# The second weight of a ternary FFN: its total and its rounding moved behind the first blocks of matmuls, its stores moved to another queue

**Profile.** One profiled execution on the slowest core, in us unless ns is written; L12 is line 12 of the kernel. 1 busy time (PEld: TensorE's weight loads), 2 busy tenths in 40 slices (PEclk: granted clock), 3 DMA queues, 4 the chain that ended last, 5 costly groups with the idle time before them and its releaser, 6 DMA issues. The chain is left out here.

```text
span 6778.7 us, 47991 instructions; the slowest of 8 cores (6736.8 to 6778.7 us)
## 1 busy us (share of the span) xinstructions
PE 3904.0 (58%) x16586; PEld 1774.0 (26%) x16586; DVE 2105.1 (31%) x3626; ACT 1333.9 (20%) x2162; POOL 170.5 (3%) x299
## 2 busy tenths in 40 slices
PE   2121200577645663767667768768454687784666
PEld 1010100233322231234234224224222233332333
DVE  5756678300001110344353353353111111111222
ACT  3333300122200000332332322322000111110000
POOL 0000012000010001000000000000000000001000
PEclk6555555788877886756756756757677798997888
DMA  2121256322253224010110110100434301106332
GB/s 78 44 87 53 77 166 219 111 62 63 86 186 124 95 92 113 25 38 1 38 38 1 38 38 1 38 25 1 124 124 127 77 32 62 62 32 180 112 112 99
DMA packets 297864, 521.96 MB, mean 77 GB/s; under 512 B 12928, under 2 KB 176800, under 8 KB 296608
## 3 DMA queue, kind: packets, MB, share of 16 engines
q1 hardware_dynamic: 247936, 343.96, 15.5%
q0 software_dynamic: 49696, 174.94, 9.1%
HBM read 358.18 MB, written 192.94 MB: 81 GB/s over the span
## 5 line engine op out<-in xcount | busy, mean ns | idle before, releaser
L785 PE MATMUL s_ps_r<-s_h1b,s_wT 128*128 128x512 bf16 x2048 | 459.9, 389 | 317.7 <-DMA s_h1b<-h 317.7
L662 PE MATMUL s_ps_r<-s_xnb,s_wT 128*128 128x512 bf16 x2048 | 460.7, 389 | 260.8 <-DMA s_xnb<-xnbf 260.8
L1696 PE MATMUL s_ps_g<-s_xb,s_wg 128*128 128x512 bf16 x1536 | 376.3, 389 | 235.1 <-DVE s_xb L1671 142.9
L1812 PE MATMUL s_ps_r<-s_hgb,s_wT 128*128 128x512 bf16 x1536 | 348.7, 391 | 225.2 <-DMA s_hgb<-hgT 158.6
L767 DVE TENSOR_TENSOR s_gb<-s_s0b,s_gb 128x512 f32<-128x512 f32 x64 | 44.3, 692 | 1289.4 <-ACT s_gb L805 1289.4
L279 PE MATMUL s_ps_tr<-s_idf,s_xtok 128*128 128x128 f32 x256 | 60.2, 413 | 596.9 <-DMA s_xtok<-x 501.7
L1702 PE MATMUL s_ps_u<-s_xb,s_wu 128*128 128x512 bf16 x1536 | 369.4, 384 | 0.0
L1582 PE MATMUL s_ps_r<-s_yb,s_wT 128*128 128x512 bf16 x1024 | 241.2, 401 | 198.5 <-DMA s_xnb<-xn1T 146.5
L785 PEld LDWEIGHTS s_ps_r<-s_h1b,s_wT 128*128 128x128 bf16 x2048 | 203.8, 100 | 573.8 <-issue 343.6
L662 PEld LDWEIGHTS s_ps_r<-s_xnb,s_wT 128*128 128x128 bf16 x2048 | 204.1, 100 | 517.0 <-issue 287.3
L1678 DVE TENSOR_TENSOR s_hg<-s_sg,s_ps_u 128x512 bf16<-128x512 bf16 x192 | 132.1, 688 | 613.1 <-PE s_ps_u L1702 613.1
(11 more groups left out here) (273 smaller groups left out, 5357.6 us busy)
## 6 DMA issues: line engine op xcount, KB each, us to landing
s_wf<-W1T POOLq DMA_DIRECT2D x64, 512.0 KB, 5.0
s_wf<-W2T POOLq DMA_DIRECT2D x64, 512.0 KB, 4.7
h<-s_h1s SPq DMA_DIRECT2D x8, 4096.0 KB, 15.5
s_h1b<-h SPq DMA_DIRECT2D x8, 4096.0 KB, 34.8
hgT<-s_hg SPq DMA_DIRECT2D x8, 3072.0 KB, 11.4
s_hgb<-hgT SPq DMA_DIRECT2D x8, 3072.0 KB, 20.3
s_xtok<-x SPq DMA_DIRECT2D x32, 512.0 KB, 8.9
xT<-s_dX SPq DMA_DIRECT2D x64, 256.0 KB, 3.3
```

What stands on the lines that cost most here:

```text
L662: S.inc(t.matmul(ps[:], wT[dc][:, ft * 128:(ft + 1) * 128], xnb[b % 2][:, dc * 512:(dc + 1) * 512], start=(dc == 0), stop=(dc == 7)), "t", ...
L785: S.inc(t.matmul(ps[:], wT[fc][:, do * 128:(do + 1) * 128], h1b[b % 2][:, fc * 512:(fc + 1) * 512], start=(fc == 0), stop=(fc == 31)), "t" ...
L1696: S.inc(t.matmul(ps_g[ft % 3][:], wg[dc][:, ft * 128:(ft + 1) * 128], xb[:, dc * 512:(dc + 1) * 512], start=(dc == 0), stop=(dc == 7)), "t ...
L1812: S.inc(t.matmul(ps[:], wT[fc][:, do * 128:(do + 1) * 128], hgb[b % 2][:, fc * 512:(fc + 1) * 512], start=(fc == 0), stop=(fc == 23)), "t" ...
```

**Timings so far.**

- time, median of 2 runs: 6888.55 us (6783.24 to 6993.87)
- the profiled execution, its own time: 6780.21 us
- span of its slowest core: 6778.7 us
- PE busy: 3904.0 us (58%)
- DVE busy: 2105.1 us (31%)
- ACT busy: 1333.9 us (20%)
- mean DMA share of stage 2's block loop, 1326 to 1775 us: 0.19 to 0.21

**Computes.**

```python
def _L0_ffn_ref(x, W1, b1, W2, b2):
    def _ternary(w):
        scale = jnp.maximum(jnp.mean(jnp.abs(w)), 1e-08)
        w_t = jnp.clip(jnp.round(w / scale), -1.0, 1.0)
        return w + jax.lax.stop_gradient(w_t - w)
    h = jnp.einsum('bsd,fd->bsf', x, _ternary(W1)) + b1
    h = jax.nn.gelu(h, approximate=False)
    out = jnp.einsum('bsf,df->bsd', h, _ternary(W2)) + b2
    return out

x = L0_attn_x
xn = _layernorm(x, axis=-1)
s = _L0_attn_ref(xn, ...)
g = _silu(_L0_ffn_ref(xn, L0_ffn_W1, L0_ffn_b1, L0_ffn_W2, L0_ffn_b2))
x = x + s * g
# layer 1 follows: layernorm, a state-space block, a gated FFN
```

**Patch.** The W2t stores are issued by GpSimd, each two tiles behind the load it follows, in place of SyncE. The two small matmuls of W2's total stand in TensorE's program ahead of block 3 and of block 4 of the loop, in place of ahead of the loop.

```diff
--- before.py
+++ after.py
@@ -542,14 +542,20 @@
                 S.inc(g.dma_start(out=wf[dc % 4][:],
                                   in_=W2T[dc * 128:(dc + 1) * 128, :]),
                       f"w{dc % 4}", 16, label=f"s2_w2B_{dc}")
+                if dc >= 2:
+                    S.wait(g, f"s2_w2t_{dc - 2}")
+                    S.inc(g.dma_start(
+                        out=W2t_d[(dc - 2) * 128:(dc - 1) * 128, :],
+                        in_=w2s[dc % 2][:]), f"o2{dc % 2}", 16,
+                        label=f"s2_w2st_{dc - 2}")
+            for dc in (30, 31):
+                S.wait(g, f"s2_w2t_{dc}")
+                S.inc(g.dma_start(out=W2t_d[dc * 128:(dc + 1) * 128, :],
+                                  in_=w2s[dc % 2][:]), f"o2{dc % 2}", 16,
+                      label=f"s2_w2st_{dc}")
 
         @block.sync
         def _(sy):
-            for dc in range(32):
-                S.wait(sy, f"s2_w2t_{dc}")
-                S.inc(sy.dma_start(out=W2t_d[dc * 128:(dc + 1) * 128, :],
-                                   in_=w2s[dc % 2][:]), f"o2{dc % 2}", 16,
-                      label=f"s2_w2st_{dc}")
             for b in range(NBLK):
                 if b >= 2:
                     S.wait(sy, f"s2_mmdone_{b - 2}")
@@ -639,15 +645,17 @@
             S.wait(t, "s2_ones")
             S.inc(t.matmul(ps_c[:, 0:2], onerow[:], sc2[:], start=True,
                            stop=True), "t", label="s2_invb")
-            S.wait(t, "s2_w2red_31")
-            S.wait(t, "s2_scale")
-            S.inc(t.matmul(ps_s[:], onec[:], acc[:], start=True, stop=True),
-                  "t", label="s2_total2")
-            S.wait(t, "s2_inv2")
-            S.inc(t.matmul(ps_c[:, 0:1], onerow[:], sc1[:], start=True,
-                           stop=True), "t", label="s2_invb2")
             S.wait_cnt(t, "w", 16)
             for b in range(NBLK):
+                if b == 3:
+                    S.wait(t, "s2_w2red_31")
+                    S.wait(t, "s2_scale")
+                    S.inc(t.matmul(ps_s[:], onec[:], acc[:], start=True,
+                                   stop=True), "t", label="s2_total2")
+                if b == 4:
+                    S.wait(t, "s2_inv2")
+                    S.inc(t.matmul(ps_c[:, 0:1], onerow[:], sc1[:], start=True,
+                                   stop=True), "t", label="s2_invb2")
                 S.wait(t, f"s2_xnb_{b}")
                 for ft in range(32):
                     if b == 0 and ft % 8 == 0:
```

**Outcome.** Change in run time: -2.8%.

| | before | after |
|---|---|---|
| median | 6985.69 us (10 runs, 6783.24 to 7022.57) | 6829.22 us (11 runs, 6603.56 to 6965.31) |
| ratio after to before | | 0.9719, 95% interval 0.9658 to 0.978 |
| profiled execution, its own time | 6780.21 us | 6616.23 us |
| span of its slowest core | 6778.7 us (core 5) | 6614.7 us (core 6) |

By that ratio the kernel is 2.8% faster. It rests on few executions: the three lowest times of each kernel (6603.56, 6616.23 and 6618.14 us against 6783.24, 6795.87 and 6831.97 us) give 0.972. The medians of all executions differ by 156 us, 2.2%.

What follows compares the result with a forecast made beforehand. The prediction took TensorE's stage 2 start, held by waits of 149 us (total of |W2|) and 128 us (xnb), as the bound. 6783.2 less 229 - 25 = 204 us leaves 6580 us; it predicted 6585 us, between 6540 and 6690.

Steps and rivals of the forecast that it cites:

- Block 0, in four groups behind the rounding of W1: Start of stage 2: block 0 runs group by group, ending near 1080 us in place of 1309.8, 229 us earlier.
- The doubt that its four short bursts run wholly at half clock: Block 0 on TensorE: at clock 0.50 a group takes near 29 us, not 14.4, and block 0 ends 30 us later.
- The sum and the rounding of W2 would be hidden: VectorE beside the blocks: sum ready at block 3, rounding (115 us) over well before block 7; neither sets the end.
- 229 - 25 = 204 us: Stage 2: 229 us won by block 0's earlier end, less 25 us given back at the borders, leaves 204 us gain.
- the 25 us for the borders: Gaps between stage 2 blocks: first and one or two later ones meet W2's traffic, 10 to 15 us each, 25 subtracted.
- A sign of it: First border, in the loading of W2: DMA engines already move 272 GB/s there at a share of 0.83.
- the time that the gain was taken from: Whole kernel: the 204 us was subtracted from 6783.2 us, the lower of two times before, leaving 6580 us.
- The strongest way to no gain: Later stages: a granted clock 5% lower takes 195 us back, time near 6775 us; chance of within 2% was 0.07.

**Why the prediction had the mechanism right and the time too low.**

The main cause. The kernel is faster because TensorE's block loop in the FFN's first stage no longer stands behind the second weight. Before, on the slowest core, its first matmul came at 1252.2 us of the profiled execution, after 149 us at the total of |W2| and 128 us for the first block of activations (xnb), whose load stood in SyncE's queue behind the stores of the rounded W2. After, it comes at 992.7 us on the slowest core, as soon as a quarter of W1 is rounded. The stage's last matmul starts 161 us earlier (medians of all cores, 1838.5 and 1677.7 us), and the whole kernel is 164 us shorter between the two profiled executions. With the move of the stores alone, and the small matmuls left ahead of the loop, the last matmul came 99 us earlier on four cores where the whole change gave 160 us. So each part hides a wait of its own: the move of the stores the one for xnb, the later place of the small matmuls the one at the total.

Block 0, in four groups behind the rounding of W1, would end near 1080 us: it ended at 1077.8. The doubt that its four short bursts run wholly at half clock did not come true. The groups took 15.7 to 16.9 us, against 14.4 us for a quarter of a whole block. Only their first 3 to 5 us were at half clock, as these windows of core 6 show (columns: stretch, length, busy by engine, granted clock, DMA share, GB/s):

```profile
992.70:998.00 5.30, 5.29 (x13) 1.88 (x14) 5.12 (x6) 1.63 (x2) 1.06 (x2) 0.50 0.66 188
...
1002.00:1009.50 7.50, 7.50 (x36) 3.21 (x33) 7.25 (x8) 2.75 (x4) 1.22 (x3) 1.00 0.60 180
...
1015.50:1019.00 3.50, 3.48 (x9) 1.27 (x10) 3.36 (x5) 0.00 (x0) 0.88 (x2) 0.50 0.61 194
1019.00:1031.00 12.00, 12.00 (x57) 5.33 (x55) 11.58 (x13) 4.81 (x7) 2.31 (x5) 1.00 0.61 181
```

The sum and the rounding of W2 would be hidden: they were, with over 120 us to spare each, though both became longer (77 and 140 us).

Two terms of the prediction's sum, 6783.2 us less 229 - 25 = 204 us, failed.

The first is the 25 us for the borders. Between two blocks TensorE waits for the store of h1 and, behind it, the load of the next xnb. The prediction gave 10 to 15 us more for each such border that meets W2's traffic, and 25 us for all of them. The two borders under the rounding were sized nearly rightly (32 and 34 us in place of 18.5, so 13.6 and 15.9 us more), but there are two of them, and the first border, under the loads for the sum, took 55.9 in place of 18.5 us: 37 us more. With the loads of W2 held back until the border was over, and nothing else changed, it took 18.6 us. A sign of it stood in the prediction: W2's loads already kept the DMA engines busy for 0.83 of that stretch, at 272 GB/s. The border is itself nearly a full load of them (5.24 MB in 18.6 us, 282 GB/s, a share of 0.88). Laid together they moved 284 GB/s at a share of 0.98. In the 55.9 us the border's own 5.24 MB took 16.7 us of the 16 engines' time, about what they take alone (16.4 us, 86.5% of a window of 19 us), and 10.63 MB of W2's loads took 38.2 us: the border grew by the engines' time of the other stream. Under the rounding only 3.4 and 4.0 MB of W2 came between. There VectorE works 3.4 us on a tile of 512 KB, in the sum 1.4 us, so it asks for the next ones later; that this sets the difference is argued and was not tested.

On core 6 the idle times between the blocks add up to 203.2 us, against 130.0 before: 73 us given back where 25 were forecast. With 73 in place of 25 the prediction's own sum reads 229 - 73 = 156 us, and the stage's last matmul ended 153 us earlier on this core.

The Trainium skill, in the page "DMA: Bandwidth & Descriptors", section "Queues, rings and completion order", says that each DMA engine goes round-robin between the queues that it has work for. The trace agrees in this: in 45 us of that border both queues advanced, with 8.22 MB for W2 and 4.74 MB for the store and the load, and neither was held until the other was done.

The second is the time that the gain was taken from. The forecast, 6585 us with a range of 6540 to 6690, missed the median of 6829.22 us. It was counted down from 6783.24 us, the lower of two times before; the median of the ten is 6985.69, 202 us more. That is the larger part of the miss and the one that put the measured time outside the range: with the right term for the borders and the same start, the sum would read 6627 us, still 202 us short. By the medians the gain was 156 us (2.2%), 48 us less than forecast, which is as much as the term for the borders lacked; so close an agreement is partly luck, as the times of one kernel scatter by far more. Lowest against lowest (6783.24 and 6603.56 us) it was 180 us, and the ratio of 0.9719 gives 2.8%, where 3.0% was forecast.

The strongest way to no gain, a lower granted clock in the later stages, did not happen: on core 6 the clock was 0.74 from the stage's last matmul to the end in both kernels, and that part of the kernel took 4911 us in place of 4919 (medians of the cores).

**What to carry to other kernels.**

When work is lifted off an engine's path and laid beside it, count the bytes, not only the instructions: its transfers fall into the gaps in which the path itself waits for transfers, and if the DMA engines are full there, the gap grows by the time of those bytes. Look in the windows for the DMA share of the stretch you move into: here a stream at 0.83, laid beside a gap that itself runs at 0.88, made a gap of 18.6 us 55.9 us long. And a long wait for a load can come from the order in which one engine issues its transfers: here 99 of 160 us came from taking stores out of the queue that also carried the next load. Last, count a gain down from the median of many times and not from the lowest of two: here these lay 202 us apart.

**What the runs showed of the hardware that was not expected.**

Two streams on different queues did not share the engines by bytes in equal parts: W2's loads (on average 3.6 KB a packet) took 67.4% of the engines' time and the h1 store with xnb (1.0 KB a packet) 32.9%, in bytes 8.22 to 4.74 MB. In sum they moved 288 GB/s from 1080 to 1125 us, hardly more than the 282 GB/s over a border without W2's traffic.

TensorE's granted clock was 0.50, the lower of its two levels, while it stood idle ahead of block 0. In the first burst, behind 23 us of idle time, it was 0.50 from 992.7 to 998 us and 1.00 from 1002 to 1009.5 us; in the second, behind only 6 us of idle time, 0.50 from 1015.5 to 1019 us and 1.00 from 1019 to 1031 us. So a pause of 6 us between bursts of 16 us cost nearly as long a start at half clock as a pause of 23 us did. Over whole blocks of 58 us the mean was 0.95 to 0.97.
